# Interleaving query rows by four instead of by two in a top-k attention loop, with the side work of its steps moved

**Profile.** How to read it: one execution, slowest core, us unless ns; L and a number is a source line. 1 busy time by engine, 2 the same in 40 slices (tenths; PEclk the granted TensorE clock), 3 DMA queues, 4 the chain that set the end, 5 groups by cost and what they waited for, 6 DMA issues and landing times. The chain is left out here.

```text
span 3300.9 us, 59887 instructions
## 1 busy us (share of the span) xinstructions
PE 2755.4 (83%) x18884; PEld 1660.7 (50%) x18884; DVE 2307.8 (70%) x7740; ACT 2090.4 (63%) x5457; POOL 1239.0 (38%) x3658
## 2 busy tenths in 40 slices
PE   3778888888878888888888888889888889876898
PEld 1233333333333456555566566556556556556565
DVE  3445444545523399799799799899898898887465
ACT  0245555555453588788787787787787787874331
POOL 2111001101000265565565565565565565575000
PEclk6689889889889699899898998998998999987899
DMA  3111011101010211211211211211211210221442
GB/s 90 33 37 40 7 33 40 25 18 38 6 43 10 47 33 35 54 33 36 52 37 31 54 39 28 53 39 29 59 38 25 57 39 21 58 49 39 93 97 65
DMA packets 111295, 137.13 MB, mean 42 GB/s; under 512 B 20448, under 2 KB 90592, under 8 KB 110464
## 3 DMA queue, kind: packets, MB, share of 16 engines
q1 hardware_dynamic: 110976, 133.25, 18.0%
HBM read 47.62 MB, written 13.24 MB: 18 GB/s over the span
## 5 line engine op out<-in xcount | busy, mean ns | idle before, releaser
L1242 ACT ACTIVATE junk<-xs,thr 128x420 bf16<-128x420 f32 (+12 forms) x832 | 465.0, 567 | 74.6 <-POOL thr L957 69.1
L1070 PE MATMUL pm<-mixin,pre_b 128*128 128x258 f32 (+15 forms) x1088 | 376.4, 465 | 99.6 <-ACT xs L1235 89.7
L1083 PE MATMUL pt<-wsc,attn 128*128 128x128 f32 x2560 | 376.3, 298 | 60.4 <-POOL wsc L938 40.2
L1083 PEld LDWEIGHTS pt<-wsc,attn 128*128 128x128 f32 x2560 | 333.9, 205 | 157.7 <-POOL wsc L938 87.9
L615 DVE TENSOR_REDUCE row_max<-po 128x1 f32<-128x384 f32 (+3 forms) x352 | 209.5, 637 | 289.7 <-PE po L457 288.7
L1036 PE MATMUL pa<-kT,qT 64*128 64x258 f32 (+3 forms) x1280 | 313.9, 485 | 92.0 <-ACT arena L1204 70.6
L1364 DVE MAX8 best<-left 128x8 f32<-128x420 f32 (+12 forms) x832 | 368.3, 483 | 0.0
L1204 ACT ACTIVATE arena<-pa,nrm 128x258 f32<-128x258 f32 (+3 forms) x640 | 276.9, 481 | 122.8 <-PE pa L1036 119.1
L1394 DVE SCALAR_TENSOR_TENSOR attn<-xs,bound,ex 128x420 f32<-128x420 f32 (+14 forms) x480 | 226.4, 500 | 137.4 <-issue 80.4
L1070 PEld LDWEIGHTS pm<-mixin,pre_b 128*128 128x128 f32 x1088 | 185.0, 209 | 221.2 <-issue 192.7
L1261 ACT COPY at<-pt 128x128 f32<-128x128 f32 (+3 forms) x512 | 198.0, 448 | 126.0 <-PE po L1121 85.5
(11 more groups left out here) (235 smaller groups left out, 5968.6 us busy)
## 6 DMA issues: line engine op xcount, KB each, us to landing
spread<-gates_dram SPq DMA_DIRECT2D x32, 512.0 KB, 7.9
mixin<-arena SPq DMA_DIRECT2D x32, 258.0 KB
mixin<-arena SPq DMA_DIRECT2D x32, 242.0 KB
mixin<-arena SPq DMA_DIRECT2D x32, 226.0 KB
mixin<-arena SPq DMA_DIRECT2D x32, 210.0 KB
mixin<-arena SPq DMA_DIRECT2D x32, 194.0 KB
parts_dram<-parts SPq DMA_DIRECT2D x16, 384.0 KB, 5.0
q_stack<-parts_dram SPq DMA_DIRECT2D x96, 64.0 KB
```

Of the source, the lines that this page charges most:

```text
L1070: ins = nc.tensor.matmul(bank[:, 0:jn], pre_b[:, :], mixin[:, m % MIX_SLOTS, j0:j0 + jn], start=True, stop=not last)
L1083: ins = nc.tensor.matmul(bank[:, P * k:P * k + P], attn[:, m % A_SLOTS, P * k:P * k + P], wsc[:, m % A_SLOTS], start=True, stop=True)
L1242: ins = nc.scalar.activation(junk[:, z, 0:width(n)], xs[:, m % X_SLOTS, 0:width(n)], ACT.Sign, scale=-1.0, bias=thr[:, s % LIVE, z:z + 1], ...
```

**Old kernel.**

| | before |
|---|---|
| median of 3 runs | 3302.65 us |
| lowest and highest | 3301.88 and 3308.47 us |
| the profiled execution | 3302.65 us, span 3300.9 us |
| TensorE busy (share of the span) | 2755.4 us (83%) |
| VectorE busy | 2307.8 us (70%) |
| ScalarE busy | 2090.4 us (63%) |
| GpSimd busy | 1239.0 us (38%) |
| mean granted TensorE clock | 0.899 |

**Computes.**

```python
k = jnp.concatenate([mk, k], axis=2)
v = jnp.concatenate([mv, v], axis=2)
q = l2norm(q)
k = l2norm(k)
dots = jnp.einsum('bhid,bhjd->bhij', q, k) * QK_SCALE
dots = jnp.einsum('hg,bgij->bhij', W_pre_th, dots)
causal = jnp.arange(n)[:, None] < col_pos[None, :]        # col_pos = arange(j) - 4
dots = jnp.where(causal[None, None], mask_value, dots)
top = jax.lax.top_k(dots, TOPK)[0]
dots = jnp.where(dots < top[..., -1:], mask_value, dots)
attn = jax.nn.softmax(dots, axis=-1)
attn = jnp.einsum('hg,bgij->bhij', W_post_th, attn)
out = jnp.einsum('bhij,bhjd->bhid', attn, v)
```

**Patch.** Within each group of 32 query rows, unit v of the four now takes the rows v, v + 4, v + 8, ... Before, the first pair of units took the first 16 rows and the second pair the last 16, alternating. The mask, the starting thresholds and the slices into `arena`, `at2` and `tail` follow. The last four queries of a tile now lie one in each of the four last units, so that both pairs of the last group make a tail (`has_tail`), the tail tile holds 32 rows a head instead of 16, and the value matmuls on it have 32 columns. In addition many entries of the table of side work move to other steps or slots, and the projection of the last tile of a batch moves from step 38 to step 37.

```diff
-        tail = sb("tail", [P, H1, PAIR * R8])
+        tail = sb("tail", [P, H1, GROUP * R8])
...
-                put(before, at((10, "AB"), (11, "B"), (12, "B"), (13, "AC"), (14, "BC")), "ns", b)
+                put(before, at((10, "AA"), (11, "B"), (12, "B"), (13, "AC"), (14, "BC")), "ns", b)
...
-                put(before, at((19, "B"), (21, "A"), (23, "BB")), "kt", b)
-                put(before, at((19, "A"), (20, "AA"), (23, "A")), "qt", b)
-                put(before, at((23, "CC"), (24, "AB"), (25, "ABBB"), (26, "AAB"), (27, "B"), (28, "B"), (29, "AAB")), "qk3", b)
-                put(now, at((1, "ABBC"), (2, "AB"), (3, "AB")), "qk1", b)
-                put(now, at((4, "B"), (5, "AB"), (6, "BB")), "vx", b)
-                put(now, at((7, "B"), (8, "BB"), (9, "AB"), (10, "B"), (12, "B"), (13, "B")), "qk2", b)
-                put(now, at((14, "A"), (15, "B"), (16, "ABC"), (17, "AB"), (18, "A")), "qk0", b)
+                put(before, at((19, "B"), (20, "C"), (22, "B"), (23, "B")), "kt", b)
+                put(before, at((18, "B"), (19, "A"), (20, "B"), (21, "B")), "qt", b)
+                put(before, at((23, "C"), (24, "ABBC"), (25, "AB"), (26, "AAB"), (27, "BBB"), (29, "ABB")), "qk3", b)
+                put(now, at((1, "ABC"), (2, "AB"), (3, "AB"), (4, "A")), "qk1", b)
+                put(now, at((4, "B"), (5, "ABC"), (7, "A")), "vx", b)
+                put(now, at((7, "B"), (8, "AB"), (9, "AB"), (11, "B"), (12, "A"), (13, "B")), "qk2", b)
+                put(now, at((14, "B"), (15, "B"), (16, "ABC"), (17, "ABC")), "qk0", b)
...
-                for o, s in enumerate((14, 22, 29, 38)):
+                for o, s in enumerate((14, 22, 29, 37)):
                     beside.setdefault(now + s, []).append(("wo", b, o))
...
             def every(u):
-                at = PAIR * R8 * (u // PAIR)
-                return slice(at + u % PAIR, at + PAIR * R8, PAIR)
+                at = GROUP * R8 * (u // GROUP)
+                return slice(at + u % GROUP, at + GROUP * R8, GROUP)
...
             def has_tail(s):
-                return SEQ[PAIR * s % SUBS] % PER_TILE == PER_TILE - PAIR
+                return SEQ[PAIR * s % SUBS] % PER_TILE >= PER_TILE - GROUP
...
-                                ins = nc.tensor.matmul(bank[at:at + HD1, col + RB - PAIR * R8:col + RB], vx[:, t + 1, HD1 * h:HD1 * h + HD1],
+                                ins = nc.tensor.matmul(bank[at:at + HD1, col + RB - GROUP * R8:col + RB], vx[:, t + 1, HD1 * h:HD1 * h + HD1],
                                                        tail[:, h, :], start=False, stop=True)
...
-                            ins = nc.scalar.copy(tail[0:MEM, :, every(n % PAIR)],
+                            ins = nc.scalar.copy(tail[0:MEM, :, every(n % GROUP)],
                                                  bank[0:MEM, P * z:P * z + P].rearrange("p (h i) -> p h i", h=H1))
...
-    mix = [np.where(np.arange(GROUP * R8)[None, :] > PAIR * (R8 * (v // PAIR) + q[:, None] // H1) + v % PAIR, UNSEEN, 0.0) for v in range(GROUP)]
+    mix = [np.where(np.arange(GROUP * R8)[None, :] > GROUP * (q[:, None] // H1) + v, UNSEEN, 0.0) for v in range(GROUP)]
...
-            seen = PAIR * R8 * (n // PAIR) + PAIR * (q // H1) + n % PAIR + 1 + MEM
+            seen = GROUP * R8 * (n // GROUP) + GROUP * (q // H1) + n % GROUP + 1 + MEM
```

**After the run.** Change in run time: +0.98%.

The changed kernel takes 3336.19 us (median of 4 runs, 3330.03 to 3339.0) against 3302.27 us before (median of 4 runs, 3298.59 to 3308.47) on the same chip: a ratio of 1.0098, with a 95% interval from 1.0077 to 1.012. That is about 32 to 34 us slower. The profiled execution was quicker than the timed ones, 3324.31 us (span 3322.4 us, mean granted clock 0.912; the timed runs had 0.906 to 0.910), so the traces show somewhat less than the whole loss.

The account below looks back on a forecast made before the run. No engine was taken as saturated: the second phase was held bound by engines handing pairs on over 32 steps a batch. Tails plus 10, last projection minus 3, side work minus 2 gave plus 5 us: 3,308 us, range 3,274 to 3,336.

Parts of the forecast that it names:

- second tail: Second phase, last group of a tile: tail work doubles from 32 to 64 steps, plus 10 us on the path.
- last projection: End of a batch in the second phase: the last projection comes one step sooner, minus 3 us.
- side work: Second phase, steady state: side work moved by a step here and there, some 8 us either way, counted as minus 2.
- the transfers at nothing: Transfers feeding the mix: rows four partitions apart win little, as they end 5.6 us of TensorE's idle time in 1,400.
- this stride as a rival: ScalarE's copies into transposed tiles: 512 copies at plus 15%, 37 us of ScalarE, perhaps half on the path; no own chance.
- strongest way to the other side: Around the scores: new side-work places remove a third of ScalarE's 80 and TensorE's 54 us waits, giving 3,268 us; faster 0.38.

**Why the prediction was right in its direction and wrong in its sum.**

**Direction and size.** The forecast was a slightly slower kernel, 3,308 us; measured were 3336.19 us, ratio 1.0098. Slower was right as the likelier side, the sum was far too small: plus 5 us where some 33 us came. That the direction came out is luck: the terms that the sum did hold (second tail, last projection, side work, and the transfers at nothing) came to about minus 3 us when measured, which cannot be told from nothing, and the whole loss came from a term that stood outside it.

**The main cause of the outcome.** ScalarE writes each unit's transposed weights with a stride; the change makes it four floats (16 bytes) instead of two (8 bytes). A copy of 512 columns went from 602 to 1096 ns, one of 128 columns from 287 to 423 ns. With the stride of two put back in the otherwise changed kernel it took 3301.01 us, 0.999 of the kernel before; with the stride of four alone put into the kernel before it took 3343.39 us, 1.0119 of it. (In these two kernels the columns are out of order; the work is the same.) So the stride costs 36 to 39 us, and all the rest of the change together nothing that can be measured. The mean granted clock hardly differed with the long copies, so it is not the cause: 0.906 to 0.912 against 0.907 to 0.914, and 0.901 to 0.904 against 0.897 to 0.902.

**The step that failed: a term left out of the sum.** The prediction named this stride as a rival, priced it at 15% of 512 copies, 37 us of ScalarE, half of it on the path, and left it out of its own sum. The rise was from 450 to 759 ns, 69%, and the group's busy time grew by 134 us. The share on the path was smaller than the half assumed, about a quarter: 36 of 149 us with the tail copies in the changed kernel, 39 of 134 us in the kernel before, where ScalarE had about 50 us a batch of 256 us to spare. How it surfaced is shown in part. TensorE's waits that end on the copies of transposed weights grew (33.8 us with short copies in the changed kernel, 60.0 us with long ones; 19.7 and 41.8 us in the kernel before), but half and more of that took the place of waits for GpSimd, and the idle time there grew by only 9.4 and 8.8 us. More came before the score matmuls, 16.8 and 15.0 us, which mostly wait until ScalarE has emptied one of the two shared banks.

By the growth from 128 to 512 columns, an element takes 0.82 ns with writes 8 bytes apart and 1.75 ns with writes 16 bytes apart. In the Trainium skill, "SBUF — State Buffer", under the DMA port swizzle, it is said that SBUF has 16-byte lines and that two accesses to a line are needed for full bandwidth. By that rule writes 8 bytes apart (two a line) are quick and writes 16 bytes apart (one a line) are not, and the traces agree. The same passage also calls a distance of four fp32 elements free; there this case's measurement decides, and it was not free. The Trainium skill, in "ScalarE: Activation LUTs", under what ACT_TABLE_LOAD costs, gives an ACTIVATE 0.833 ns an element; the 0.82 ns of the short copies agrees with it, the 1.75 ns of the long ones does not.

**The second tail was sized well.** The prediction put 10 us on the path for the doubled tails. Leaving the second tail out of the changed kernel with short writes brought 3301.01 us down to 3289.11 us; by the ratios to the kernel before that is 0.3% or 10 us, with an interval from 2 to 17 us. The term was right, its parts less so: the tail's matmuls, copies and wider value matmuls took 39 us of engine time more and not 56 us, and about a quarter of that came through and not a fifth. This holds for tail copies of 260 ns; in the changed kernel they take 427 ns, and that part is counted with the stride.

**The transfers gave nothing, as predicted.** Reading eight partitions four apart instead of two lowered the DMA share from 0.19 to 0.13, and alone left the time at 0.9994 of before (0.9982 to 1.0006). The waits had said so: in the 1,400 us looked at, transfers ended only 5.6 us of TensorE's idle time before the mix. The Trainium skill, in the section on the DMA port swizzle of "SBUF — State Buffer", lets groups of four partitions share a port, so eight rows over 32 partitions reach twice the ports of eight rows over 16; the fall in the DMA share agrees with that, and the time shows that the transfers did not bound the phase.

**The table of side work was undersized.** It was counted as minus 5 us, with the last projection. Alone in the kernel before it gave 21 us (3285.52 us, 0.9936); the changed kernel with the old table took 3374.26 us, 38 us more than with the new one. The prediction's strongest way to the other side was that new places take out a third of the 134 us that ScalarE and TensorE wait around the scores. The gain was real, and smaller than the cost of the stride, but those waits shrank by only 17 us with the table alone (79.9 to 70.6 us and 53.6 to 45.6 us). What came with the new table in every pair of kernels is a higher mean granted clock: 0.908 to 0.916 against 0.897 to 0.902 alone, 0.906 to 0.912 against 0.892 to 0.895 in the changed kernel, where TensorE's busy time fell from 2812.1 to 2737.8 us. That the clock brings the gain is not shown, and why it rose stays open.

**The sum as measured**, each step a ratio of two runs: rows by four minus 2 us (not distinguishable from zero), the new table minus 11, the second tail plus 10, the write stride plus 36: plus 33 us. The order matters, since the table is worth 11 us in this place, 21 us alone in the kernel before and 38 us with the long copies.

**What to carry to other kernels.**

A new interleaving of rows changes the stride of every access that scatters by it; each needs its price, not only the transfer for which it is attractive. A copy's price per element is read from two widths of the same instruction, and a stride never used in a trace has no price there: give it a wide term, or a factor of two, in the sum. An engine that was idle for a fifth of the loop did not hide all of an added 134 to 149 us: about a quarter came through, most of it not before the matmuls that reuse the longer copies' banks but before others that wait for the same engine.

**What was unexpected of the hardware.**

ScalarE's copies of fp32 from PSUM into SBUF cost 0.82 ns an element with writes at a distance of 8 bytes and 1.75 ns at 16 bytes, a factor of 2.1 between two and four floats; other distances were not tried. Writes of adjacent floats are no quicker than those two floats apart: the copy of 128 x 512 into `qT`, whose writes are adjacent, takes 588 ns in the kernel before, that into the strided tile 602 ns.

```profile
L1183 ACT COPY qT<-pa 128x512 f32<-128x512 f32 x64 | 36.3, 588 | 17.7 <-PE pa L1023 17.7
```
